# Two-layer graph network: ScalarE's laps of the count build written out, and a tile's norm moved to the end of a step

### What is the reference?

```python
h = relu(layernorm(x))
x = x + relu((segment_sum(h[src], dst) + h) @ W0)             # layer 0
h = relu(layernorm(x))
u = (1 + eps) * h + segment_sum(h[src], dst)                  # layer 1
u = elu(bn(u @ W1 + b1)); u = elu(bn(u @ W2 + b2)); u = elu(bn(u @ W3 + b3))
x = x + u @ W4 + b4
```

### What does the change do?

In each step of ScalarE the norm with its relu (`norm_relu`) now stands behind all sixteen window copies, directly ahead of the copy of the high half (`high`); before, it stood behind the twelfth. The three laps of ScalarE's loop are written out as straight code, with constant addresses and wait values in place of register values.

```diff
@@ def step(i, t0, n=None, b=None) of ScalarE @@
                     copy_windows(i, t0, 4)
                     if n is not None:
                         relu_out(n, b)
-                    copy_windows(i, t0 + 4, 8)
+                    copy_windows(i, t0 + 4, 12)
                     if n is not None:
                         norm_relu(n, b)
-                    copy_windows(i, t0 + 12, 4)
-                    if n is not None:
                         high(n)
...
-                with act.Fori(1, LAPS) as k:
+                for k in range(1, LAPS):
                     for h in range(ROUND):
                         step(k * LAP, h * STEP, k * ROUND + h - 1 - LEAD, (h - 1 - LEAD) % 2)
```

### What does the profiler show before the change?

How to read it: one execution, slowest core, us unless ns; L and a number is a source line. 1 busy time by engine, 2 the same in 40 slices (tenths; PEclk the granted TensorE clock), 3 DMA queues, 4 the chain that set the end, 5 groups by cost and what they waited for, 6 DMA issues and landing times.

```text
span 794.6 us, 16879 instructions
## 1 busy us (share of the span) xinstructions
PE 737.8 (93%) x4834; PEld 480.7 (60%) x4834; DVE 521.4 (66%) x1348; ACT 444.3 (56%) x879; POOL 189.6 (24%) x301
## 2 busy tenths in 40 slices
PE   2977999899899998999999896999999999999897
PEld 2744877677677784665666563555555555555586
DVE  6688999799799421211213235877767898888684
ACT  3868888788688520110111024665665687775793
POOL 4600144333333322000000195049005300000300
PEclk9989999999999999999999997999999999999999
DMA  7000011111111143000002020000000100000043
GB/s 206 9 16 1 15 48 42 42 40 47 35 46 45 61 140 102 1 1 1 0 0 106 3 70 36 1 3 0 0 0 1 47 1 0 0 27 1 0 152 125
DMA packets 33702, 29.26 MB, mean 37 GB/s; under 512 B 8713, under 2 KB 31658, under 8 KB 33644
## 3 DMA queue, kind: packets, MB, share of 16 engines
q1 hardware_dynamic: 28358, 23.29, 9.6%
q10 hardware_dynamic: 5286, 5.30, 2.0%
HBM read 19.09 MB, written 9.49 MB: 36 GB/s over the span
## 4 chain that ended last, share of the span: by engine, by line
PE 66%; DVE 11%; issue 7%; POOL 6%; DMA 4%; ACT 3%; DVEq 1%; ACTq 1%; SPq 0%; POOLq 0%
PE ps L1460 31%; PE ps L1268 12%; PE ps L1274 5%; PE ps L1510 4%; DVE oh_key L955 4%; PE ps L1363 4%; PE ps L1241 3%; PE ps L1415 3%; POOL counts L552 1%; DMA feat_dram<-hl 1%; DVE oh_b L949 1%; POOL counts L556 1%; POOL ln_tmp L532 1%; ACT counts L683 1%; DMA wmax_dram<-w 1%
## 5 line engine op out<-in xcount | busy, mean ns | idle before, releaser
L683 ACT ACTIVATE counts<-ps 128x350 f32 x392 | 163.8, 492 | 28.6 <-PE ps L1366 12.1
L1274 PE MATMUL ps<-feat,counts 128*128 128x256 f16 (+1 forms) x1250 | 165.3, 274 | 1.8 <-DVE feat L871 0.9
L1268 PE MATMUL ps<-counts,feat 128*128 (+1 forms) x700 | 134.8, 353 | 2.0 <-DMA feat<-feat_dram 1.1
L1460 PE MATMUL ps<-act_hi,counts 128*128 128x448 f16 x448 | 123.2, 357 | 7.5 <-issue 7.5
L1274 PEld LDWEIGHTS ps<-feat,counts 128*128 (+2 forms) x1250 | 110.6, 98 | 22.6 <-issue 2.7
L1363 PE MATMUL ps<-oh_key,oh_b 128*128 128x350 f16 x392 | 96.7, 317 | 15.9 <-ACT counts L683 13.3
L767 ACT ACTIVATE e_buf<-counts,bn_shift,bn_scale 128x448 f32 (+1 forms) x112 | 84.8, 757 | 47.8 <-DVE t_buf L1121 26.6
L1268 PEld LDWEIGHTS ps<-counts,feat 128*128 128x128 f16 x700 | 67.6, 98 | 65.3 <-issue 2.4
L759 ACT ACTIVATE counts<-ps,bias 128x448 f32 x28 | 17.7, 636 | 158.6 <-PE ps L1415 158.6
L955 DVE TENSOR_SCALAR oh_key<-iota_key,t_key 128x350 f16<-128x350 f16 x392 | 101.9, 323 | 0.0
L940 DVE TENSOR_SCALAR u_hi<-ps 128x448 fp32r<-128x448 f32 x14 | 8.7, 623 | 120.6 <-PE ps L1415 74.1
(11 more groups left out here) (177 smaller groups left out, 1013.6 us busy)
## 6 DMA issues: line engine op xcount, KB each, us to landing
counts<-in_L_gnn_W_dram SPq DMA_DIRECT2D x2, 2048.0 KB, 7.8
counts<-in_x_dram ACTq DMA_DIRECT2D x4, 768.0 KB, 9.6
xt<-in_x_dram SPq DMA_DIRECT2D x24, 128.0 KB
x_dram<-xt SPq DMA_DIRECT2D x24, 128.0 KB, 1.7
feat_dram<-hl SPq DMA_DIRECT2D x23, 128.0 KB, 1.9
last_rows<-x_dram SPq DMA_DIRECT2D x4, 384.0 KB, 3.5
last_rows<-x_dram SPq DMA_DIRECT2D x3, 512.0 KB, 4.5
out_dram<-last_rows SPq DMA_DIRECT2D x3, 512.0 KB, 3.2
```

Of the source, the lines that this page charges most:

```text
L683: act.activation(counts[:, :, bass.ds(first, WIN)], ps[t % BANKS][:, 0:KEYS].rearrange("p (a w) -> p a w", w=WIN), ACT.Copy).then_inc(wind ...
L1268: pe.matmul(ps[6 + f][:, 0:w], feat1[:, s, part * D + f * P:part * D + (f + 1) * P], flat_counts[:, bass.ds(s * AW + col, w)], start=(s == ...
L1274: pe.matmul(ps[6 + b][0:w, 0:D], flat_counts[:, bass.ds(s * AW + tile * P, w)], feat[:, s, part * D:(part + 1) * D], start=(s == 0 and par ...
L1460: ins = pe.matmul(ps[bank + m][:, 0:DW], wt[l][:, k, cols], a[:, slot, :], start=(start and n == 0), stop=(stop and n == 2))
```

### How fast was the old version?

| | before |
|---|---|
| median of 3 runs | 795.98 us (794.32 to 797.09) |
| profiled execution: its own time | 796.4 us |
| profiled execution: span | 794.6 us |
| TensorE busy | 737.8 us (93%) |
| VectorE busy | 521.4 us (66%) |
| ScalarE busy | 444.3 us (56%) |
| GpSimd busy | 189.6 us (24%) |
| mean granted TensorE clock | 0.979 |

### What happened to the run time?

Faster: a run takes 1.1% less time than it did.

| | before | after |
|---|---|---|
| median | 795.79 us (794.32 to 797.09, 4 runs) | 787.11 us (787.0 to 787.29, 4 runs) |
| profiled execution: span | 794.6 us | 785.5 us |
| mean granted TensorE clock | 0.979 | 0.989 |
| first to last product of the count build | 41.9 to 268.0 us = 226.1 us | 42.2 to 258.9 us = 216.7 us |
| from there to the end of the span | 526.6 us | 526.6 us |

The ratio is 0.9888, 95% interval 0.9866 to 0.9911: 8.7 us faster. In the profiled executions the whole difference lies in the build, and the stages behind it hand it on unchanged. (The build here is the count build, from the start of its first product to the start of its last.)

What follows compares the result with a forecast made beforehand. The prediction took TensorE to set the pace in the counting laps, with ScalarE close behind. Two jumps gave 7.5 us and the move 0: 796.0 - 7.5 = 788.5 us, range 785 to 793 us.

Steps and rivals of the forecast that it cites:

- The path: Counting laps: ScalarE stands still 2.60 us at its jump back; TensorE, its PSUM banks full, idles 2.30 us behind it.
- The clock: Behind the pause at ScalarE's jump, TensorE is granted 0.68 of its clock over 5.3 us, a mean of two levels.
- The size of the jumps: Two jumps between ScalarE's laps: step 12.56 us against 8.79 us, 3.77 us more each; written out, 7.5 us go.
- The move: Norm behind sixteen copies: half a microsecond a step back for ScalarE, 0 for TensorE, within 2 us over 19 steps.
- Handing the gain on: Stages behind the build, which TensorE also bounds, pass on the gain of 7.5 us.
- The strongest way to a slower kernel: Joined norm and high copy idle TensorE 0.6 us more in each of 19 steps: 11 us, 800 us; slower 0.04.

### Why was the prediction right?

The main cause is ScalarE's jump from the end of a lap back to its head. In the kernel before it happened twice, and each time ScalarE stood still for 2.6 to 2.7 us. With the laps written out and the norm left where it was, the kernel took 788.03 us against 796.37 us: 8.3 us, which is as much as the whole change measured (8.7 us; the two intervals overlap). With the norm moved and the loop kept it took 798.61 us, no faster at all. With the norm moved and one of the two jumps left it took 794.53 us, 4.1 us less than with both, and the trace had one stall of 2.85 us where before had two. (Half of 8.7 us would have been 791.4 us: with the norm moved a jump costs more, 10.1 us for the two by the medians.)

- The path. The prediction said that ScalarE's stall reaches TensorE, which idles behind full PSUM banks. Right: TensorE's waits for ScalarE between 105 and 250 us fell from 7.4 to 0.3 us.
- The clock. It said that TensorE runs at a mean 0.68 of its clock for 5.3 us behind a pause, a mean of two levels. Right: the trace of before has two levels there, 0.50 from 153.9 to 156.9 us and 1.00 from 152.7 to 153.3 and again from 157.5 us, and the same window now runs at 1.00. With the loop kept but 96 instructions later in the program, the second pause, of 2.32 us, was not followed by a low clock, and that jump cost 2.5 us where the first, with the low clock, cost 4.1 us. So most of the price is the pause, and some 1.6 us is the clock behind it.
- The size of the jumps. Predicted were 7.5 us for two, taken from one step of 12.56 us against 8.79 us and doubled. This term of the sum was too small. The second jump's step took 216.83 - 203.63 = 13.20 us, and the steps behind the jumps were longer too, 168.47 - 159.21 = 9.26 us and 226.02 - 216.83 = 9.19 us. Counted so, the two jumps cost 3.77 + 0.47 + 4.41 + 0.40 = 9.1 us, near the measured 8.7 us. That is 1.5 us more than was forecast, and 788.5 us lay 1.4 us above the measured 787.11 us. The norms of the kernel before on which this rests:

```profile
168.47 0.60 ACT L645 ACTIVATE w<-xt,ln_tmp 128x256 f32<-128x256 f32 x1 [0.64 <-POOL ln_tmp L534]
...
208.94 0.81 ACT L683 ACTIVATE counts<-ps 128x350 f32 x2 [2.74 <-issue]
...
216.83 0.59 ACT L645 ACTIVATE w<-xt,ln_tmp 128x256 f32<-128x256 f32 x1
...
226.02 0.60 ACT L645 ACTIVATE w<-xt,ln_tmp 128x256 f32<-128x256 f32 x1 [0.68 <-POOL ln_tmp L534]
```

- The move. Predicted was zero, within 2 us. With the laps written out that holds: 788.49 us with the norm moved, each lap being a loop of one pass, against 788.03 us with the norm at its old place. With the loop kept the move gave a ratio of 1.0019 (0.9998 to 1.004), a loss of 1.5 us that may be as much as 3.2 us, as a jump behind norm and high half pauses TensorE longer. The reason given for zero holds as well. ScalarE got its waits for GpSimd back and spends them waiting for TensorE (6.4 us between 105 and 250 us), since TensorE sets the pace. The kernel with written-out laps and the old norm waits 0.73 us for GpSimd at a norm and has steps of 8.71 us there, no longer than the 8.82 us of the changed kernel.
- Handing the gain on. Right: from the last product of the build to the end, both kernels take 526.6 us in their profiled executions. That they agree so closely is in part luck: the same part took up to 529.8 us in the profiles of other variants.
- The strongest way to a slower kernel, norm and high half together starving TensorE in each step for 11 us in all, didn't come about: 0.3 us of waits. Something of it shows where ScalarE's jump still follows the pair: there the pause was 2.76 us in place of 2.30 us.

Register work is at most a small part. In the kernel with one jump (norm moved), steps inside the loop and steps written out take 8.77 and 8.76 us. With the norm at its old place four steps away from a jump take 35.2 us in the loop and 34.8 us written out, so 0.1 us a step may be the loop's body. A loop's end without a jump back costs next to nothing: with each lap a loop of one pass the kernel took 788.49 us.

What makes the jump dear is the bringing in of its code, as far as traces show it. ScalarE (435 instructions in its lap) needed 2.5 to 2.7 us from branch to head, VectorE (359) and TensorE (728) 0.3 us, and ScalarE itself 0.13 to 0.26 us in the 17 jumps back of the dense layers, over 18 to 108 instructions. In each of the nine long jumps that were traced an 8 KB packet of instructions starts between ScalarE's branch and the head; in none of the short ones does it. Why VectorE and TensorE did without such a packet over 359 and 728 instructions is not shown. The place 96 instructions later, where I had taken the jump to be cheap, rested on no trace and was not borne out: there it still took 2.7 us from branch to head, and the kernel 796.47 us against 797.32 us. In the written-out laps of the changed kernel one 8 KB packet starts for every 127 to 130 instructions of ScalarE. At what length between 108 and 435 instructions ScalarE's jump turns dear is open, and so is whether the written-out code of another kernel would keep up as it does here.

### What carries over to other kernels?

Look at an engine's waits marked "issue" at the head of a loop: the 2.6 to 2.7 us at each jump back of the kernel before were no data dependency, and of the first 2.60 us, on the engine that empties banks for TensorE, 2.30 us passed to TensorE. Behind seven of the nine long jumps traced TensorE's clock was lowered on top (0.68 or 0.69 over 5.3 us), behind the other two it stayed at 1.00. See whether the profile lists instruction transfers right behind the jump; the short loops of the same engine, which jumped back in under 0.3 us here, can stay. For a loop of few passes, try written-out code on that one engine (issue waits of 5.3 us fell to 0.4 us here, with three passes); the other engines can keep their loops if their own branch-to-head time is short, as the 0.3 us of VectorE and TensorE here. Take the price from every occurrence in the trace and from the steps behind it, not from the first one doubled.

### What did the runs show of the hardware?

- The jump back from lap to lap cost three engines differently: 0.3 us on VectorE and TensorE, 2.5 to 2.7 us on ScalarE. The branch instruction was short in each case (45 ns on ScalarE, 56 ns on VectorE, 228 ns on TensorE). On ScalarE the stall comes on top of the branch's 45 ns.
- Behind each jump back of ScalarE over 435 instructions, two or three 8 KB packets of instructions moved; behind those of VectorE over 359 and of TensorE over 728 instructions none did (no instruction packet from 145 to 156 us in the kernel after, where both jump back). Short jumps back of ScalarE, over 18 to 108 instructions, took 0.13 to 0.28 us from branch to head and moved none.
- TensorE was granted 0.68 over the 5.3 us behind a pause of 2.30 us and 0.69 behind one of 2.43 us in the kernel before, but 1.00 behind pauses of 2.32 and 2.35 us with the loop 96 and 32 instructions later. In the same two traces a pause of 2.50 and one of 2.28 us were followed by 0.68. The length of the pause alone doesn't tell which it will be; what does is open.
- Two programs with the same looped build differed by over 2 us in one profile each: 226.1 us in the kernel before, 267.1 - 43.5 = 223.6 us with the 96 idle instructions. So I draw no conclusion under 3 us from build lengths of single profiles of this kernel.
